# Hi parts and low digits cast on ScalarE, the first one-hots made one program earlier, four projections moved from the first program to the second

### What does this kernel compute?

```python
xn = layernorm(x)                                  # x: 6250 x 256, f32
# graph part: 200000 edges sorted by dst, self loops added
deg  = segment_sum(1, dst) + 1;  dinv = rsqrt(deg)
h    = xn @ W
gnn  = segment_sum(h[src] * dinv[src] * dinv[dst], dst) + b
gnn  = where(gnn > 0, gnn, prelu_a * gnn)
# linear attention, 4 heads of 32: k is softmaxed over all nodes
q, k, v = split(xn @ W_qkv)
mix  = (softmax(k, nodes)^T v applied to q * 32**-0.5) @ W_out + b_out
x = x + gnn + mix
# 8 experts of 512, top 2 of 8 for each row
y = layernorm(x)
x = x + sum over the two best experts of weight * (relu(y @ W1 + b1) @ W2 + b2)
```

### What does the change do?

Five edits in three programs:

- `AFTER_COUNT` is 5 instead of 9, so the first program projects 39 blocks instead of 43, and the second 10 instead of 6 (six among its first seven steps, four among the next seven).
- The high bf16 part of a block is cast by ScalarE straight from `x_all` with the scale dinv for two blocks of three (32 of 49); VectorE keeps every third.
- The low digit's cast to bf16 goes from VectorE (a multiplication with the mask `inside`) to a plain copy on ScalarE, unmasked; the key digit is still masked on VectorE.
- The one-hots of units 0 to 3 of block 0 are made on VectorE in the second program, ahead of `keep_lists(6)`, instead of at the start of the third.
- Some semaphores are merged (`s_glist`, `s_count`).

```diff
-AFTER_COUNT = 9
+AFTER_COUNT = 5
+TOPS_BY_DVE = 3
...
-                over_blocks(pe, body, SPLIT - AFTER_COUNT + 4, SPLIT - AFTER_COUNT + 6)
+                over_blocks(pe, body, SPLIT - AFTER_COUNT + 4, SPLIT)
                 pe.wait_ge(s_deg, 3)
                 pe.matmul(psum[7][:, 0:1], ones[:], flag[:, 3:4], start=True, stop=True).then_inc(s_deg, 1)
-                over_blocks(pe, body, SPLIT - AFTER_COUNT + 6, SPLIT)
...
-        Z_OPS = 5
-        PROJECT = [4, 2, 0, 0, 0, 0, 0]
+        Z_OPS = 4
+        PROJECT = [6, 4, 0, 0, 0, 0, 0]
...
                     dve.wait_ge(s_hs, b + 1)
-                    dve.tensor_copy(parts[:, b, 0, :], hs).then_inc(s_hi, 1)
+                    if b % TOPS_BY_DVE == 0:
+                        dve.tensor_copy(parts[:, b, 0, :], hs).then_inc(s_hi[1], 1)
                     if b % 2 == 1:
                         wait(dve, s_low_even, (b - SEVENTH) // 2 + 1)
-                    dve.wait_ge(s_hi, b + 1)
+                    by_dve = b // TOPS_BY_DVE + 1
+                    if b % TOPS_BY_DVE == 0:
+                        dve.wait_ge(s_hi[1], by_dve)
+                    else:
+                        dve.wait_ge(s_hi[0], b + 1 - by_dve)
                     dve.tensor_tensor(rest_buf[:, n, :], hs, parts[:, b, 0, :], ALU.subtract).then_inc(s_rest, 1)
...
-                    dve.tensor_tensor(z_lists[:, 0, 0:m, :], lo_i[:, 0:m, :], inside[:, 0:m, :],
-                                      ALU.mult).then_inc(s_z, 1)
...
                 gather_rows()
+                dve.wait_ge(s_listed, 1)
+                for u in range(RING):
+                    for j, hot, iota, n in ((0, hot_lo_u, iota_lo, P), (1, hot_key_u, iota_key, KEYS)):
+                        mine = lists[:, j, 0, u * UNIT:(u + 1) * UNIT].rearrange("p (v j) -> p v j", j=JN)
+                        last = dve.tensor_tensor(
+                            hot[:, u, :, :, :],
+                            iota[:].unsqueeze(1).to_broadcast([P, UNIT // JN, n, JN]),
+                            mine.unsqueeze(2).to_broadcast([P, UNIT // JN, n, JN]), ALU.is_equal)
+                    last.then_inc(s_hot, 1)
                 keep_lists(6)
...
+                def top_part(b):
+                    act.activation(parts[:, b, 0, :], x_all[:, b, :], ACT.Copy, scale=dinv[:, b:b + 1]
+                                   ).then_inc(s_hi[0], 1)
...
+                def low_digits(c):
+                    m = min(SEVENTH, DENSE - c * SEVENTH)
+                    act.wait_ge(s_z, Z_OPS * c + 1)
+                    act.copy(z_lists[:, 0, 0:m, :], lo_i[:, 0:m, :]).then_inc(s_zlo, 1)
...
                         first_part(b)
+                        if b % TOPS_BY_DVE and b < 6 * SEVENTH:
+                            top_part(b)
                         if b > 0:
                             second_part(b - 1)
+                        if b % TOPS_BY_DVE and b >= 6 * SEVENTH:
+                            top_part(b)
+                        if n == 0 and c >= 3:
+                            low_digits(c - 3)
...
                 second_part(BLOCKS - 1)
+                for c in range(4, 7):
+                    low_digits(c)
...
                 def stack(c):
                     pe.wait_ge(s_z, Z_OPS * (c + 1))
+                    pe.wait_ge(s_zlo, c + 1)
...
-            for u in range(UNITS):
+            for u in range(RING, UNITS):
                 unit(0, u)
```

More of the change, by code:

```diff
@@ L750, in gps_layer @@
         s_dinv = sem("s_dinv")
-        s_hi = sem("s_hi")
+        s_hi = [sem("s_hi_act"), sem("s_hi_dve")]
         s_rest = sem("s_rest")
@@ L754, in gps_layer @@
         s_tab = [sem(f"s_tab{n}") for n in range(HS_RING)]
-        s_glist = sem("s_glist")
         s_mid = sem("s_mid")
@@ L773, in gps_layer @@
         s_stack = sem("s_stack")
+        s_hot = sem("s_hot")
+        s_zlo = sem("s_zlo")
         s_listed = sem("s_listed")
@@ L899, in gather_rows @@
                     dve.tensor_tensor(beyond, deg_m[:, DENSE:BLOCKS].unsqueeze(2).to_broadcast(shape),
-                                      iota_k[:].unsqueeze(1).to_broadcast(shape), ALU.is_le).then_inc(s_glist, 1)
-                    dve.wait_ge(s_glist, 1)
+                                      iota_k[:].unsqueeze(1).to_broadcast(shape), ALU.is_le).then_inc(s_z, 1)
+                    dve.wait_ge(s_z, Z_OPS * 7 + 1)
                     dve.scalar_tensor_tensor(out=glist[:], in0=beyond, scalar=NOWHERE, in1=ell[:, DENSE:BLOCKS, :],
@@ L1224, in gps_layer @@
         s_b2 = sem("s_b2")
-        s_hot = sem("s_hot")
         s_bank = sem("s_bank")
@@ L1648, in gps_layer @@
         s_planned = sem("s_planned")
-        s_count = sem("s_count")
         s_plan = sem("s_plan")
@@ L1766, in link @@
                 dve.wait_ge(s_plan, planned[0])
-            dve.wait_ge(s_count, 1)
+            dve.wait_ge(s_planned, 1)
             counted = ps_cnt[:, 0:EXPERTS]
@@ L1786, in experts_vector @@
                                    ALU.add, ALU.min))
-            dve.wait_ge(s_planned, 1)
+            dve.wait_ge(s_planned, 2)
             link(dve.tensor_copy(tile_i.rearrange("p a k -> p (a k)"), ps_cnt[0:1, P:4 * P]))
@@ L1828, in experts_tensor @@
             pe.wait_ge(s_slot, SLOT_OPS * (BLOCKS - 1) + 1)
-            pe.matmul(ps_cnt[:, 0:EXPERTS], ones_b[:], picked[:], start=True, stop=True).then_inc(s_count, 1)
+            pe.matmul(ps_cnt[:, 0:EXPERTS], ones_b[:], picked[:], start=True, stop=True).then_inc(s_planned, 1)
             pe.wait_ge(s_plan, PLAN - 1)
```

### Where does the old version spend its time?

How to read it: one execution, slowest core, us unless ns; L and a number is a source line. 1 busy time by engine, 2 the same in 40 slices (tenths; PEclk the granted TensorE clock), 3 DMA queues, 4 the chain that set the end, 5 groups by cost and what they waited for, 6 DMA issues and landing times.

```text
span 1634.9 us, 43918 instructions
## 1 busy us (share of the span) xinstructions
PE 1494.4 (91%) x13882; PEld 1334.7 (82%) x13883; DVE 1042.1 (64%) x2952; ACT 657.4 (40%) x1671; POOL 901.7 (55%) x678
## 2 busy tenths in 40 slices
PE   4998244999999999999999999999959999999996
PEld 3786143888888889888888888888849999999995
DVE  6575798666666666666666666777744545455553
ACT  3545453433333344444433333333404444444442
POOL 3112665488888888888888887111113444444443
PEclk8899665999999999999999999999979999999998
DMA  8111225455455443321111111111153444434441
GB/s 262 46 38 62 80 84 150 121 89 86 84 88 88 82 80 65 56 44 38 34 33 33 33 33 33 37 47 44 59 173 70 70 71 68 71 67 66 74 68 26
DMA packets 133388, 116.49 MB, mean 71 GB/s; under 512 B 37763, under 2 KB 126498, under 8 KB 133174
## 3 DMA queue, kind: packets, MB, share of 16 engines
q0 software_dynamic: 69392, 54.01, 20.4%
q1 hardware_dynamic: 63350, 61.10, 12.8%
q10 hardware_dynamic: 576, 0.53, 0.1%
HBM read 89.27 MB, written 48.82 MB: 84 GB/s over the span
## 4 chain that ended last, share of the span: by engine, by line
PE 78%; DMA 2%; DVE 2%; issue 1%; SPq 0%; POOL 0%; POOLq 0%; ACT 0%; DVEq 0%
PE psum_all L1602 43%; PE psum_all L1851 11%; PE psum_all L1860 10%; PE psum_all L1547 8%; PE psum_all L1558 3%; DMA out<-kv_region 2%; PE psum_all L1840 1%; DVE kv_region L1415 1%; PE psum_all L1572 1%; PE psum_all L1565 1%; PE psum_all L1559 1%; DMA x_rows<-kv_region 0%; POOL out L1717 0%; SPq L1683 0%; DMA kv_region<-x_rows 0%
## 5 line engine op out<-in xcount | busy, mean ns | idle before, releaser
L1602 PE MATMUL psum_all<-r_region,kv_region 128*128 128x256 bf16 x6468 | 821.1, 272 | 3.0 <-DVE io L1432 3.0
L1602 PEld LDWEIGHTS psum_all<-r_region,kv_region 128*128 128x128 bf16 x6468 | 595.5, 98 | 67.6 <-DVE io L1432 3.5
L1344 POOL DMA_INDIRECT kv_region<-hs_rows,glist x320 | 514.8, 1609 | 99.0 <-issue 93.1
L1376 ACT CAST kv_region<-psum_all 128x490 bf16<-128x490 f32 (+1 forms) x572 | 321.0, 562 | 563.7 <-PE psum_all L1547 562.3
L1717 POOL DMA_INDIRECT out<-kv_region x105 | 165.4, 1575 | 244.8 <-DMA out<-kv_region 168.3
L1415 DVE TENSOR_TENSOR kv_region<-iota_lo,lists 128x1024 bf16<-128x1024 bf16 x352 | 242.7, 689 | 24.3 <-PE psum_all L1547 15.5
L1356 POOL DMA_INDIRECT x_rows<-wk,slot_i x98 | 119.6, 1221 | 215.1 <-DVE slot_i L1491 158.3
L1547 PE MATMUL psum_all<-kv_region 128*128 128x98 bf16 x2816 | 225.3, 210 | 6.0 <-DVE kv_region L1415 5.6
L1547 PEld LDWEIGHTS psum_all<-kv_region 128*128 128x128 bf16 x2816 | 190.3, 98 | 20.7 <-DVE kv_region L1415 7.6
L1851 PE MATMUL psum_all<-kv_region 128*128 128x128 f32 x1680 | 206.3, 276 | 0.0
L1860 PE MATMUL psum_all<-r_region,kv_region 128*128 x840 | 198.5, 379 | 0.0
(11 more groups left out here) (253 smaller groups left out, 1426.4 us busy)
## 6 DMA issues: line engine op xcount, KB each, us to landing
kv_region<-x_rows SPq DMA_DIRECT2D x105, 129.0 KB, 2.1
hs_rows<-g_region SPq DMA_DIRECT2D x49, 128.0 KB, 1.7
io<-xnt SPq DMA_DIRECT2D x49, 128.0 KB, 2.2
r_region<-in_x SPq DMA_DIRECT2D x12, 512.0 KB, 4.8
io<-in_x SPq DMA_DIRECT2D x48, 128.0 KB, 2.1
out<-io SPq DMA_DIRECT2D x48, 128.0 KB, 1.8
xnt<-io POOLq DMA_DIRECT2D x42, 128.0 KB, 2.0
kv_region<-hs_rows,glist POOLq DMA_INDIRECT x320
```

The source lines that it names most:

```text
L1344: pool.indirect_dma_start(out=acc[:, j, :], in_=hs_rows[:, :], out_offset=None, in_offset=bass.IndirectOffsetOnAxis(ap=glist[:, j, slot:sl ...
L1376: act.copy(adj[:, r, :, k * BANK_COLS:k * BANK_COLS + n], ring[:, 0:BLOCKS * BANK_COLS].rearrange("p (i q) -> p i q", q=BANK_COLS)[:, :, 0 ...
L1602: last = pe.matmul(ps_am[r][:, 0:D], adj[:, rd, i, :], parts[:, i, j, :], start=(i == 0 and j == 0), stop=(i == BLOCKS - 1 and j == PARTS ...
```

### How long did it take before?

| what | value |
|---|---|
| median of 3 runs | 1636.7 us (1635.2 to 1637.65) |
| the profiled execution | 1636.71 us, span 1634.9 us |
| TensorE busy over the span | 1494.4 us (91%) |
| VectorE busy | 1042.1 us (64%) |
| ScalarE busy | 657.4 us (40%) |
| GpSimd busy | 901.7 us (55%) |
| mean granted TensorE clock | 0.953 of full speed |

### What happened to the run time?

New time over old: 0.994, so faster.

The changed kernel takes 1626.7 us (median of 6 runs, 1625.3 to 1628.7) against 1636.8 us before (median of 6, 1635.2 to 1637.7): 10.0 us less, ratio 0.994 with an interval of 0.9929 to 0.9952. Its profiled execution has a span of 1625.5 us against 1634.9, 9.4 us less. The gain is 0.6% of the time, small but clear of the spread of the runs.

The account below looks back on a forecast made before the run. The third program was taken as bound by TensorE, the second from about 176 to 266 us by VectorE; projections -0.5, casts and digits -8, one-hots +1.5 gave -7 us, so 1629.7 us, range 1624 to 1635.5.

Parts of the forecast that it names:

- That the third program keeps its pace: Third program: it runs at TensorE's pace and the change leaves its steps alone, so only its first product's start counts.
- Four fewer projections end the first program about 4 us sooner, at 138 us, 3 to 4 us come back, 0 to 1 us is left: First program's end and second's early steps: ends 4 us sooner, 3 to 4 us given back, move worth 0 to 1 us.
- Casts and multiplications leave VectorE, 8 us are gained: Second program, 176 to 266 us, VectorE-bound: loses 10 plus 4 us of work, gains 1.5 us per seven blocks, 8 in all.
- way to slower: Second program: ScalarE paces every block, VectorE waits, the 8 us vanish, one-hots and projections cost 4 us: 1640.5 us; slower 0.05.
- The early one-hots cost 1.5 us net: Before the second program's last copy: four units add 4.3 us; the third program returns 2.5 to 3 us; net cost 1.5.

### Why was the prediction right in its total and wrong in its terms?

The prediction was 1629.7 us, 1624 to 1635.5; 1626.7 us lies inside, and faster was the likeliest side. The sum of -7 us came from three terms, and each was off. Four places on VectorE are named below: the flag, its last instruction in the first program; the column maxima of the attention, after all projections; the reciprocal, which needs TensorE's products for the attention's context; and the last list copy, its last instruction in the second program.

**Main cause.** Two parts of the change carry the 10.0 us, each about half. The first is the earlier start of the second program: with four projections fewer in the first program its first VectorE instruction came 7.7 us sooner, and 4.2 us were given back by the column maxima. The second is the low digits, which left VectorE where it paces the second program: put back alone, they cost 4.4 us of time and 4.2 us between the column maxima and the last list copy. The kernel with only the projections and early one-hots changed saves 5.6 us, the one with only the high parts and digits moved 5.3 us. The high parts gave next to nothing: put back alone they cost 1.8 us of time, inside the noise, and 0.5 us of the second program, and none once the digits were back. How much of the time is the projections' stays open: with them put back the kernel kept 3.6 us at the median, but its runs fall into two groups, near 1627.4 and 1633.1 us. In the traces the stretch from the flag to the column maxima is shorter by 5.0 us through the move with the high parts on VectorE (42.1 against 37.1) and by 3.4 us with two thirds of them on ScalarE (42.1 against 38.7).

**That the third program keeps its pace: right.** From its second group of nine large products to the end of the span it is 1353.2 us before and 1353.1 us after.

**Four fewer projections end the first program about 4 us sooner, at 138 us, 3 to 4 us come back, 0 to 1 us is left: wrong, and the step that failed is the first.** The place of the new end was nearly right: VectorE's flag came last, and ended at 137.4 us. The gain was not. TensorE's last product of the first program started at 141.83 us before and ended at 142.9, so the end of the work moved by 5.4 us. TensorE's own work there ended at 135.0 us after the change, sooner by the whole four times 1.94 us, but the flag took over. And the pause between the last work and VectorE's first instruction shrank from 4.1 to 1.8 us, which the prediction did not have; what fills that pause was not isolated. Together the second program's first VectorE instruction moved from 146.97 to 139.25 us, 7.7 us. What came back was a little over the 3 to 4 us: 4.2 us by the column maxima, of which 1.6 us are ScalarE's new casts in the same queue as the projections (36.75 us for the stretch with them, 35.12 us with high parts and digits put back). The net is 3.4 us in the traces.

**Casts and multiplications leave VectorE, 8 us are gained: the mechanism was half right, the size wrong.** VectorE was the bound between the column maxima and the last list copy, and about 15 us of its work went. But 4.6 us were gained in that stretch. The high parts were counted as the larger part (10 of 14 us of work) and gave almost nothing: VectorE waits 7.2 us for ScalarE's version of them, in 12 waits, in every traced kernel that has them there, and not at all with them put back. The prediction set ScalarE's pace at 1.0 us a block against 1.06 us and still counted 1.5 us per seven blocks; seven blocks from 201.88 to 209.32 us before (7.44 us) became 196.94 to 204.27 us (7.33 us). It named this waiting as its way to slower; the waiting came, not the slowdown. The digits are handled between each seven blocks, where VectorE has no partner to wait for, and gave 4.2 us of their 4.6. A further 2.2 us went into a wait that the prediction did not have: VectorE now reaches the reciprocal at 220.4 us and waits until 223.89 us for TensorE's context products, 3.5 us against 1.3 before.

**The early one-hots cost 1.5 us net: wrong in size, and the sign not settled.** They cost 4.32 us on VectorE ahead of the last list copy, as said. They return 4.7 to 5.5 us, not 2.5 to 3: from the last list copy to the second group of nine products it takes 10.7 us with them (12.3 us in one trace) and 15.4 to 16.2 us without. Put back, they left the time as it was, 1626.2 us. The earlier start of TensorE and the shorter run of the 64 pairs give 3.6 us of it, 1.2 and 2.4. The rest, 1.1 to 1.9 us, is the clock in the products behind the pairs. Before, TensorE ran the pairs and the first nine large products at a granted clock of 0.50; after, the clock was at 1.00 in time for the products, and four products of the attention and the first nine of the large ones took 1.09 and 1.16 us in place of 2.04 and 1.96.

Two terms came out better than forecast and the third worse (by 2.9 and 2.6 us against 3.4 us in the traces). That they nearly cancel is luck: a total that is 3 us off hides three terms that are each off by about 3 us.

### What carries over to other kernels?

Before a stage is shortened, multiply the count by the row's pace, then ask which engine ends the stage next: here four projections were 7.8 us of TensorE, and VectorE's last instruction took over after 5.4 us. Work moved from a bound engine to a free one was worth nearly its whole length where the bound engine goes alone (the digits, 4.2 of 4.6 us), and almost nothing in a chain where it waits for the result at once (the high parts, 0.5 us gained for 10 us of work). In a gain made of several edits, put each back alone and compare stretches as well as times: the total here was nearly right while the edit counted as the largest gave almost nothing.

### What did the runs show of the hardware?

TensorE's granted clock rises at different delays after the first work of a phase, with the same instructions: from 0.50 (1.2 GHz) to 1.00 (2.4 GHz) about 4 us after the third program's first pair in the changed kernel and about 9 us after it in the kernel with the high parts put back, both with half the one-hots ready. In the kernels that make all one-hots in the third program, where TensorE waits 0.49 us for VectorE between units, it took 11 to 12 us. The page "TensorE: Matmul & The Clock Gate" of the Trainium skill says, in "What's actually happening", that "the default state is throttled, and activity releases the throttle"; the traces agree, as the clock stood at 0.50 in the idle stretch ahead of each of these starts and was 1.00 under the steady products. The clock alone moved stretches of a span by 1 to 3 us: 1.6 us between the two kernels named, from the last list copy to the second group of products, and 2.7 us in 42 products for the attention's context (4.96 us with the projections put back, 7.66 us with projections and one-hots put back). It may also be the reason for the two groups of runs with the projections put back, whose mean clocks do not overlap (0.958 to 0.962 and 0.953 to 0.957), but no trace of the slower group was taken, so that stays open.

VectorE's time for one and the same cast depends on GpSimd. Timelines of the changed kernel, VectorE's high-part cast twice, and GpSimd's subtraction beside the second:

```profile
183.43 0.29 DVE L848 CAST r_region<-g_region 128x256 bf16<-128x256 f32 x1
...
186.63 0.96 DVE L848 CAST r_region<-g_region 128x256 bf16<-128x256 f32 x1 [0.18 <-ACT g_region L1031]
```

```profile
186.75 0.68 POOL L981 TENSOR_TENSOR r_region<-g_region,r_region 128x256 bf16<-128x256 f32 x1
```

The cast takes 0.29 us alone and 0.96 us where GpSimd's 0.68 us falls into it, and it ends 0.16 us after GpSimd does. In the second program of the kernel before, the 42 casts with no such subtraction of GpSimd beside them took 0.28 to 0.42 us, and the seven with one 0.73 to 1.30 us. The page "Trainium Architecture — The Big Picture" of the Trainium skill says, in "What this means for kernel authors", that VectorE and GpSimd share a port pair under an exclusive lock and do not split its bandwidth; this pair of rows agrees, as 0.96 us is about the cast's 0.29 and GpSimd's 0.68 us one after the other. The casts of 1.30 us are 0.3 us longer than that, which stays open.
